# The tokens' inverse standard deviation computed on POOL as a power of minus one half

### What does this kernel compute?

```python
def _layernorm(x, axis=-1, eps=1e-05):
    m = jnp.mean(x, axis=axis, keepdims=True)
    v = jnp.var(x, axis=axis, keepdims=True)
    return (x - m) / jnp.sqrt(v + eps)
...
x = x + _L0_xattn_ref(_layernorm(x, axis=-1), ctx_768, ...)
x = x + _L0_ffn_ref(_layernorm(x, axis=-1), ...)
x = x + _L1_xattn_ref(_layernorm(x, axis=-1), ctx_768, ...)   # two more layernorms inside, on its text stream
...
x = x + _L3_ffn_ref(_layernorm(x, axis=-1), ...)
```

### What does the change do?

The root's square root on ACT and reciprocal on DVE are replaced by an addition of epsilon and a power with exponent -0.5 on POOL, with a semaphore wait between the two. POOL does them ahead of its other work in each of the nine stages, apart from l1a's second root, where DVE adds epsilon and POOL takes the power. The epsilon column becomes a column of -0.5.

```diff
-    def on_act(act):
-        act.wait_ge(core.consts_ready, 1)
-        act.activation(std[:], x.mv[:, :, 1], ACT.Sqrt, bias=core.eps[:, 0:1]).then_inc(std_ready, 1)
+    def on_pool(pool):
+        pool.wait_ge(core.consts_ready, 1)
+        pool.tensor_scalar(x.rstd[:], x.mv[:, :, 1], EPS, None, ALU.add).then_inc(var_ready, 1)
+        pool.wait_ge(var_ready, 1)
+        pool.tensor_tensor(x.rstd[:], x.rstd[:], wide(core.minus_half[:, 0:1], [P, NT]), ALU.pow).then_inc(rstd_ready, 1)
 
     def on_dve(dve):
-        dve.wait_ge(std_ready, 1)
-        dve.reciprocal(x.rstd[:], std[:]).then_inc(rstd_ready, 1)
         dve.wait_ge(rstd_ready, 1)
...
 # in each stage
             @block.scalar
             def _(act):
-                on_act_rstd(act)
...
             @block.gpsimd
             def _(pool):
+                on_pool_rstd(pool)
...
 # the second root of l1a
                 st.done(dve.tensor_tensor(var2[:], core.rstd[:], core.rstd[:], ALU.mult))
-                dve.tensor_tensor(var2[:], var2[:], core.mv[:, :, 1], ALU.mult).then_inc(var2_ready, 1)
+                st.done(dve.tensor_tensor(var2[:], var2[:], core.mv[:, :, 1], ALU.mult))
+                dve.tensor_scalar(var2[:], var2[:], EPS, None, ALU.add).then_inc(var2_ready, 1)
...
-                dve.wait_ge(std2_ready, 1)
-                st.done(dve.reciprocal(rstd2[:], std2[:]))
-
+                dve.wait_ge(rstd2_ready, 1)
...
-                act.wait_ge(var2_ready, 1)
-                act.activation(std2[:], var2[:], ACT.Sqrt, bias=core.eps[:, 0:1]).then_inc(std2_ready, 1)
...
+                on_pool_rstd(pool)
+                pool.wait_ge(var2_ready, 1)
+                pool.tensor_tensor(rstd2[:], var2[:], wide(core.minus_half[:, 0:1], [P, NT]), ALU.pow).then_inc(rstd2_ready, 1)
```

More of the change, by code:

```diff
@@ L94, in __init__ @@
         self.zero = self.sb("zero", [P, 1])
-        self.eps = self.sb("eps_column", [P, 1])
+        self.minus_half = self.sb("minus_half", [P, 1])
         self.rows = self.sb("bias_rows", [1, NROWS])
@@ L216, in _ @@
                 pool.memset(core.ones_row[:], 1.0)
-                pool.memset(core.eps[:], EPS)
+                pool.memset(core.minus_half[:], -0.5)
                 pool.memset(core.zero[:], 0.0)
@@ L356, in token_rstd @@
     s = Named(s, x.data.name)
-    std = s.sb("token_std", [P, NT])
-    std_ready, rstd_ready = s.sem("std_ready"), s.sem("rstd_ready")
-    def on_act(act):
-        act.wait_ge(core.consts_ready, 1)
-        act.activation(std[:], x.mv[:, :, 1], ACT.Sqrt, bias=core.eps[:, 0:1]).then_inc(std_ready, 1)
+    var_ready, rstd_ready = s.sem("var_ready"), s.sem("rstd_ready")
+    def on_pool(pool):
[3 more added lines that the diff above has]
+        pool.tensor_tensor(x.rstd[:], x.rstd[:], wide(core.minus_half[:, 0:1], [P, NT]), ALU.pow).then_inc(rstd_ready, 1)
     def on_dve(dve):
-        dve.wait_ge(std_ready, 1)
-        dve.reciprocal(x.rstd[:], std[:]).then_inc(rstd_ready, 1)
         dve.wait_ge(rstd_ready, 1)
-    return on_act, on_dve
+    return on_pool, on_dve
 def stage_l0_xattn(core, s4d):
@@ L385, in stage_l0_xattn @@
     with Scratch(core, "l0x") as s:
-        on_act_rstd, on_dve_rstd = token_rstd(core, s)
+        on_pool_rstd, on_dve_rstd = token_rstd(core, s)
         xn = [s.sb(f"xn{u}", [P, D]) for u in range(2)]
@@ L1161, in stage_l1_attention @@
     with Scratch(core, "l1a") as s:
-        on_act_rstd, on_dve_rstd = token_rstd(core, s)
+        on_pool_rstd, on_dve_rstd = token_rstd(core, s)
         xn = s.sb("xn", [P, D])
-        rstd2, std2, var2 = s.sb("rstd2", [P, NT]), s.sb("std2", [P, NT]), s.sb("var2", [P, NT])
+        rstd2, var2 = s.sb("rstd2", [P, NT]), s.sb("var2", [P, NT])
         unseen = s.sb("unseen", [P, NT, S])
@@ L1178, in stage_l1_attention @@
         p_film = s.ps("p_film", [P, CH])
-        (var2_ready, std2_ready, xn_ready, xn_turned, xnT_ready, q_done, qT_ready, kT_ready,
+        (var2_ready, rstd2_ready, xn_ready, xn_turned, xnT_ready, q_done, qT_ready, kT_ready,
          scores_done, score_ready, best_ready, shifted, exp_done, taken_ready, inv_ready, probs_ready, minus_ready, A_turned, AT_blank, AT_ready,
          v_ready, c_done, c_ready, steps_sem) = s.sems_of(
-            "var2_ready std2_ready xn_ready xn_turned xnT_ready q_done qT_ready kT_ready "
+            "var2_ready rstd2_ready xn_ready xn_turned xnT_ready q_done qT_ready kT_ready "
             "scores_done score_ready best_ready shifted exp_done taken_ready inv_ready probs_ready minus_ready A_turned AT_blank AT_ready "
@@ L1616, in stage_l1_ffn @@
     with Scratch(core, "l1f") as s:
-        on_act_rstd, on_dve_rstd = token_rstd(core, s, text)
+        on_pool_rstd, on_dve_rstd = token_rstd(core, s, text)
         gain, bias, inner = (s.sb(n, [P, D]) for n in ("gain", "bias", "inner_bias"))
@@ L1736, in stage_l1_ffn, with _ @@
         with nc.Block() as block:
-            @block.scalar
-            def _(act):
-                on_act_rstd(act)
+            @block.gpsimd
+            def _(pool):
+                on_pool_rstd(pool)
             @block.vector
```

### What does the profiler show before the change?

One profiled execution on the slowest core, in us unless ns is written; L12 is line 12 of the kernel. 1 busy time (PEld: TensorE's weight loads), 2 busy tenths in 40 slices (PEclk: granted clock), 3 DMA queues, 4 the chain that ended last, 5 costly groups with the idle time before them and its releaser, 6 DMA issues. The chain is left out here.

```text
span 1116.9 us, 21671 instructions
## 1 busy us (share of the span) xinstructions
PE 752.8 (67%) x7873; PEld 553.6 (50%) x7883; DVE 760.6 (68%) x2393; ACT 404.8 (36%) x775; POOL 380.6 (34%) x478
## 2 busy tenths in 40 slices
PE   4787488466666958353799655439799999951232
PEld 2565244245454936331798434225678787730111
DVE  4789568699994247555588357674356787859985
ACT  3688543243333044231223242415254444420121
POOL 3554699333334041057244100010022222214454
PEclk9899699555555669555899959759799999975555
DMA  8500000011100050011644200000000000000000
GB/s 306 186 2 2 1 1 1 5 56 54 42 1 1 2 88 6 1 57 48 196 162 155 90 1 1 1 0 1 1 2 3 3 2 3 2 1 1 9 10 19
DMA packets 23419, 42.56 MB, mean 38 GB/s; under 512 B 2658, under 2 KB 13507, under 8 KB 22580
## 3 DMA queue, kind: packets, MB, share of 16 engines
q1 hardware_dynamic: 21044, 36.50, 9.9%
q0 software_dynamic: 2272, 4.69, 1.3%
HBM read 22.56 MB, written 8.40 MB: 28 GB/s over the span
## 5 line engine op out<-in xcount | busy, mean ns | idle before, releaser
L3061 POOL TENSOR_TENSOR l3x_probs<-l3x_E,l3x_inv 128x1024 f32<-128x1024 f32 x16 | 30.9, 1933 | 98.9 <-DVE l3x_inv L3103 98.9
L2054 POOL DMA_INDIRECT moe_replies<-l1gb_inbox x39 | 37.7, 967 | 56.8 <-DVE l1gb_inbox L2203 52.2
L362 ACT ACT_TABLE_LOAD x8 | 10.3, 1283 | 114.8 <-PEq L151 114.8
L2154 ACT ACTIVATE l1gb_hidden<-l1gb_hidden 128x512 f32<-128x512 f32 x39 | 24.6, 630 | 74.9 <-DVE l1gb_hidden L2189 70.6
L2100 PE MATMUL l1gb_p_h<-l1gb_xT,l1gb_w_now 128*128 128x128 f32 x312 | 44.6, 288 | 6.1 <-issue 5.0
L680 POOL TENSOR_TENSOR l0x_kspread<-l0x_kT,l0x_groupmask 128x512 f32<-128x512 f32 x32 | 32.7, 1042 | 44.7 <-ACT l0x_kT L604 44.6
L963 PE MATMUL l0f_p_h<-l0f_hpad,l0f_taps 128*128 128x512 f32 x96 | 43.2, 596 | 3.3 <-DVE l0f_hpad L1025 3.2
L3089 DVE TENSOR_REDUCE l3x_top<-l3x_p_s 128x8 f32<-128x512 f32 x32 | 20.6, 686 | 35.9 <-PE l3x_p_s L2932 35.9
L2100 PEld LDWEIGHTS l1gb_p_h<-l1gb_xT,l1gb_w_now 128*128 128x128 f32 x312 | 39.5, 198 | 10.2 <-issue 9.3
L3522 PE MATMUL l3fb_p_h<-identity_bf,l3fb_hq 128*128 128x128 bf16 x64 | 8.3, 310 | 52.7 <-DVE l3fb_hq L3401 49.6
L3387 POOL TENSOR_TENSOR l3fb_h_a<-l3fb_h_a,l3fb_h_big 128x512 f32<-128x512 f32 x16 | 22.6, 1434 | 58.3 <-DVE l3fb_h_big L3381 58.3
(11 more groups left out here) (696 smaller groups left out, 2439.5 us busy)
## 6 DMA issues: line engine op xcount, KB each, us to landing
l1gb_w_now<-params_l1w SPq DMA_DIRECT2D x39, 256.0 KB, 2.6
params_l1w<-in_l1w SPq DMA_DIRECT2D x2, 2048.0 KB, 11.9
l_toeplitz<-s4d_lags SPq DMA_DIRECT2D x64, 64.0 KB
moe_slots<-l1f_blank SPq DMA_DIRECT2D x1, 2535.0 KB, 15.8
l1gb_inbox<-moe_slots SPq DMA_DIRECT2D x9, 260.0 KB, 4.7
params_l3x<-in_l3x SPq DMA_DIRECT2D x1, 2048.0 KB, 22.2
l1g_rows<-moe_replies SPq DMA_DIRECT2D x8, 256.0 KB, 5.6
params_l2x<-in_l2x SPq DMA_DIRECT2D x1, 1028.5 KB, 15.9
```

The costliest lines, as they stand in the source:

```text
L2054: pool.indirect_dma_start(moe.replies[:, :], bass.IndirectOffsetOnAxis(inbox[:, j, D:D + 1].bitcast(I32), 0), outbox[:, j, :], None).then_ ...
L3061: pool.tensor_tensor(Pn[:], E[:], wide(inv[:].rearrange("p a j -> p j a").unsqueeze(3), [P, J, 2, S]), ALU.mult)\
```

### How long did it take before?

| | |
|---|---|
| median of 3 runs | 1116.97 us (1116.35 to 1122.05) |
| span of the profiled execution | 1116.9 us |
| DVE busy | 760.6 us (68%) |
| PE busy | 752.8 us (67%) |
| ACT busy | 404.8 us (36%) |
| POOL busy | 380.6 us (34%) |
| ACT table loads on the root's line, L362 | 8, 1283 ns each |
| POOL, sum of two 128x64 tensors (L806) | 319 ns |

### What was predicted before the run?

The prediction took the inverse root, which nearly everything awaits at a stage's start, as the path. Stage wins and losses summed to 1.4 us won, 1115.6 us, with a range of 1108 to 1135.

### Did it help?

| | before | after |
|---|---|---|
| median | 1118.56 us (1116.35 to 1122.05, 4 runs) | 1141.47 us (1135.7 to 1143.46, 4 runs) |
| profiled span | 1116.9 us | 1139.7 us |
| ACT busy | 404.8 us | 391.6 us |
| POOL busy | 380.6 us | 411.5 us |

What follows compares the result with a forecast made beforehand.

Steps and rivals of the forecast that it cites:

- l1a's second root: In l1a: the stage wins 0.6 us and gives back 0.6 at its second root.
- l3x: Start of l3x: wins nothing, as PE is busy with the context's keys there.
- the term for the power: On POOL at the stages' starts: a power no row prices, guessed near 1.0 us, several times a simple operation.
- the sum: Over the stages' starts: wins and losses add up to 1.4 us won, giving 1115.6 us.
- the prediction's own list: Stage starts: l0x, l1o, l2a, l2f win 0.6 us each, l0f about 1; l1f loses 1.3, l1ga 0.7.
- The addition ahead of the power: On POOL at the stages' starts: adding epsilon before the power takes about 0.15 us.
- the slower case: POOL's power runs almost element by element, 4 us each: 1143 us; chance 0.3 for any slowdown over 0.5%.
- The first attention stage (l0x): Start of l0x: wins 0.6 us; the loads ahead of Exp, Silu and Gelu stay.
- A cheap power: All stages' starts: a power as cheap as a sum wins each 0.8 us more, 1108 us.
- POOL's own first work: Start of l1f: PE's first matmul waits for POOL's 4.32 us clearing and the table, now started later; loses 1.3 us.
- In l0f: Start of l0f: DVE's tiny operation, held 2.74 us by POOL's 2.76 us product, runs ahead of it; wins about 1 us.

### Why was the prediction wrong?

The prediction was 1115.6 us, no change that matters, in a range of 1108 to 1135. Measured were 1141.47 us against 1118.56.

A stage is named by its layer: l0x, l2a and l3x begin the cross-attentions of layers 0, 2 and 3, l1a is layer 1's attention, the names with an f are feed-forward blocks, l1o adds the text stream, and l1ga prepares the experts of layer 1.

**The main cause** is the duration of POOL's power. It takes 2.92 us for 128x16 numbers and stands on the path in front of nearly every stage, in place of a table load (1.28 us), a square root (0.31) and a reciprocal (0.25). With the power replaced by a subtraction of the same shape at the same places (0.22 us; this leaves the inverse root out), the kernel took 1117.25 us, 24 us less than the change and a little less than before (ratio 0.9972). With every power done twice it took 1168.39 us, 27 us more. The time follows the power's length at both ends.

**The step that failed was the term for the power.** It was guessed at 1.0 us, since no row priced it. It was 2.92 us, at the nine places that the sum counts (the first cross-attention of layer 3, l3x, left out), and that shifts the sum by 9 x 1.92 = 17 us, from 1115.6 to about 1133. With the power at 2.92 us the prediction's own list gives 16 us of the 23 that were lost: the root was to be ready 1.3 us behind the barrier, and in the stage that only adds the text stream (l1o) DVE's first operation came 3.33 us behind, against 1.92 before. The addition ahead of the power, put at 0.15 us, took 0.26. The prediction named the slower case, a power of 4 us and 1143 us, as its strongest rival, but kept its time outside the range. That was the error in judgement. That the rival's 1143 us lies near the measured 1141.47 is in part luck, as its power was 1.1 us too long. For an operation that no row prices, the range has to reach as far as its slow case.

**The first attention stage (l0x) was misread.** The prediction had it win 0.6 us, with the load taken off its path and the loads ahead of Exp, Silu and Gelu all staying. But ACT waits there not only for the root but also for a fill that POOL does, and the power pushed that back. Moreover, ACT's first function now needed a load of its own, which came behind the wait for the fill, where the load for the square root had run while ACT had nothing else to do. ACT's first tile started 5.69 us behind the stage's start instead of 2.22. Part of this came back, since that load now serves the Exp too: before, the Exp had a load of its own. The whole kernel has 18 loads instead of 26: the root's eight and this Exp's are gone, and one is new. The first finished tile was added to x 26.76 us behind the start instead of 24.86. The page "ScalarE: Activation LUTs" of the Trainium skill says, in "Table-load gate", that the compiler places a load right before the ACTIVATE that needs it. The trace agrees here: the load started at 14.32 and the tile at 15.62, though ACT had been idle since the barrier.

**A cheap power** was to make the kernel 9 us faster than before (1108 us). With the power made a subtraction it was 3.4 us faster (1117.25 against 1120.62). The first work of the nine stages, added up, starts 3.8 us earlier in it. The stage l1f still starts its first matmul 0.5 us later than before, l0f wins 0.2 us at its start where the list has it win nearly 2, and l1a with its two roots wins 1.2 us where the list has 1.6.

**POOL's own first work** was read rightly in kind. The prediction had l1f lose because PE's first matmul waits for POOL's clearing and table; it started 7.93 us behind the stage's start instead of 4.71. With the power added to the kernel before, for nobody to wait on, 6.5 us were lost, mostly through this (l1f took 3.2 us more as a whole) and through a clearing in l2a that DVE waits for (its first tile there came at 3.82 us instead of 2.00). The prediction did not count the one in l2a.

**In l0f** the prediction had DVE's tiny operation escape the POOL product that had held it for 2.74 us, and win 1 us. It escaped (0.18 us, and ACT's tiles began 3.51 us behind the stage's start instead of 4.70), but the product, itself later, held the first operation on the weights for 2.74 us instead. The second operation on the weights came 2.47 us later than before. The hold moved to what DVE had to do while the product ran. As a whole the stage took 4.1 us more, of which the start explains 2.5; the rest stays open.

**l1a's second root** was to give back the 0.6 us won at the first. It gave back more: after the power at the first root ACT's first tile came 7.90 us behind the stage's start instead of 3.73, as two powers stand in a row on that path. This one is the power's size again, with POOL's second one 0.35 us longer beside a DVE operation (3.27 us instead of 2.92). With each power done twice, the one beside that DVE operation took 3.27 us and the one behind it 2.89, so it is the neighbour and not the data. In the same way POOL's addition took 0.68 us in l2f, where DVE works beside it, instead of 0.26; this is part of why l2f lost 1.8 us at its start and not 1.4.

**l3x** was to win or lose nothing, as PE is busy with the context's keys. That held, but only just: PE's first transposition came 3.70 us behind the start against 3.73, and PE had already waited 0.16 us for DVE's tile.

**What the stages do not settle.** In the profiled executions l0x as a whole took 108.8 us after and 109.5 before, in spite of the later start, and l3x took 197.3 against 199.8. In l0x this is seen in one step: from the fourth to the fifth finished tile the kernel before took 8.96 us and the changed one 6.53, and the granted clock from 50 to 60 us was 0.59 before and 0.83 after. Over l3x it was 0.95 and 0.97. In the other direction, the experts' stage and the one behind l2a (l1gb, l2b) took 4.4 us more than in the trace of before, but they took 4.9 to 5.3 us more, too, with the power made simple, done twice, or done for nobody. The trace of before was thus probably a quick execution in these two stages, and the power's length is no cause of it. Whether the change itself had a hand in the clock of l0x was not tried.

### What carries over to other kernels?

A small operation should be moved to an idle engine only when that engine's latency for it is known. A power on 16 columns took POOL 2.92 us, longer than a table load, a root and a reciprocal together (1.84), and behind these barriers that latency is what the other engines wait for. Where no row prices an operation, measure it by itself before it goes on the path of nine stages. And look at what stands behind it on its new engine, at where a table load goes that is no longer forced early, and at which later load it makes needless.

### What did the runs show of the hardware?

- POOL's power takes 2.92 us for 128x16 numbers, on variances and on a constant tile alike (2.93 us in l0x and l1f on ones), a second call as long as the first (2.90). POOL's subtraction of the same shape takes 0.22 us. If the difference goes by columns, it is an estimated (2.92 - 0.22) / 16 = 0.17 us for each; only this one shape was run. A product of 128x1024 takes 1.93 us on POOL, 1.9 ns a column, so by this estimate the power costs some ninety times as much a column. The Trainium skill's page "GPSIMD Engine Reference", section 3.1, gives about 2.6 cycles for an element of an elementwise sum, an estimated 2.2 ns at its 1.2 GHz. The long product agrees roughly.
- In both kernels a DVE operation that began beside a POOL product of 128x1536 (2.75 us) ended only behind it: before, one of 128x16 took 2.74 us (0.18 after), and after, one of 128x512 took 2.74 us (0.49 before). The power did not hold DVE: a reduction of 128x512 took 0.68 us beside it and 0.68 us before, and with the power added to the kernel before, DVE's 16 two-input operations of l1o took 4.29 us, as without it.
- Where an ACT function waited for nothing else, it started 0.01 to 0.02 us after its table load (load 14.32 to 15.60, tile 15.62), and in l2f loads began 0.01 to 0.02 us behind the operation ahead of them. The page "ScalarE: Activation LUTs" of the Trainium skill, section "What ACT_TABLE_LOAD costs", gives 1283 ns for the load and another 1380 ns for draining. The 1283 ns are in this trace, and the 1380 are not.
- A load can run ahead of a wait: in l2f after, one began at 779.53 and ended at 780.81, and the function that needed it waited for PE until 781.67. In l0x the load stood behind the wait for POOL's fill.
